# A two-layer transformer in one kernel: bias rows loaded group by group behind the first stores, later fetches spread over the first units

## The chip, the cores and the metric

The kernel runs on one core of a Trainium2 chip. TensorE (PE) multiplies matrices into eight PSUM banks; VectorE (DVE), ScalarE (ACT) and GpSimd (POOL) work elementwise; SyncE (SP) issues DMAs, and here GpSimd issues some as well. The engines run on their own and meet at semaphores. Each engine takes its instructions strictly in the order of the program, so whatever waits holds up all that stands behind it. The metric is the device time of one execution in microseconds (us); lower is better.

## What is computed

The input x has 4 batches of 1024 positions and 128 features. Four blocks follow each other, each with a residual:

```python
x = x + attention_a(layernorm(x))   # 16 heads of 8, softmax(q k^T / sqrt(8) - |i-j| * 0.5**h) v, biases
x = x + ffn(layernorm(x))           # 128 -> 512, 9 butterfly stages, gelu, 9 butterfly stages, -> 128
x = x + attention_b(layernorm(x))   # q, k, v through latents of 64 a head, rotary halves, causal
x = x + ffn(layernorm(x))           # the same weights again
```

A butterfly stage is linear: it mixes pairs of the 512 hidden features by 2x2 weights. The linear parts are folded into the weights once: the nine up stages into the 128x512 matrix `WUP`, the nine down stages into `WDNT`.

## The kernel before

**Units and steps.** Attention is done in units, one for each layer, batch (4) and group of four heads (4). A unit of the first layer has 16 steps, one of the second 12. A step takes 512 queries against 128 keys: PE computes scores (`scores`, L487, plus the tile of near distances, L470), ScalarE the exponentials (L647), PE the weighted sum of values (`weighted`, L509). In the same steps PE computes every score once more, with queries and keys exchanged (pieces, L542, 64 a unit), and DVE takes their maxima (L775). Pieces run 20 ahead of the next unit: before unit 0's first scores come 84 pieces, 64 of unit 0 and 20 of unit 1. When the maxima of a unit are complete they are transposed (`rows`, L552), DVE copies them to `MT` (L782), and SP writes them into a row of `QA` (`maxima`, L916, four DMAs): the scores of that unit wait for this (`maxed`).

**What a unit reads.** For each group of heads there is one part of `QA` (queries) and `KA` (keys). `load_unit` (L896 to L903) fills it with eight DMAs from scratch tensors in DRAM, `qs` and `ks`, in which queries and keys stand as high and low parts. The bias rows (distances between blocks) are further rows of `QA` and `KA`, the same for all batches of the first layer. They first go from the inputs to DRAM tensors `bias_q` and `bias_k`, and from there to the rows (L1032, L1034): 18 DMAs, 16 of 72 KB and two of 512 KB, that is 2.2 MB.

**The start.** Chunks of 512 positions are numbered (batch, half); in the plan they stand as (-1, b, j). For each: `start` (statistics, L232; POOL then raises the variance to the power -1/2, RS, L869), `norm` (L243), `normed` (a transposition), `query` twice (projection to q and k, then POOL computes the low parts, L877), `value`, and two `store`s to `qs` and `ks` (L249). Batch 0 is done ahead of everything; the six chunks of the other batches are spread over the steps of units 0 to 3, one from each ninth step on: `start` in step t = 1, 10, 19, ..., `norm` in t+5, queries in t+8 and t+9, stores in t+12 and t+13.

**The other work around the change.** `butterflies` is a generator on POOL: 18 stages, each with its weights loaded by POOL (L995) and some 6 to 12 operations (L973). `widen(n)` runs n of them; before, four run ahead, then one behind each `start` and `query` of the later chunks. `fetch_rows` loads the rows of x of batches 1 to 3 (L954), `fetch_stages` nine sets of weights of later blocks (L963). `fold` (L568) makes the second attention's weights from them, in PE instructions that stood in unit 1. The item `widen` lets PE transpose `WDNT` when POOL signals `widened` (L855).

**What sets the order.** The class `Plan` holds a list of items for each step, `early` (ahead of `weighted`) and `late` (behind it). All engines walk the same lists and take what is theirs. There is no clock: SP issues an item as soon as the items ahead of it are issued and its own semaphores allow. `early[-1]` is the list ahead of the first step. An item `load` waits until the batch's stores have landed (`first_stored`), and from unit 4 on until the last unit of that group has been used.

## Time and profile before

| | us |
|---|---|
| three runs | 1728.63, 1729.86, 1734.99 |
| median | 1729.86 |
| the profiled execution | 1736.84 |
| its span, first to last instruction | 1735.0 |

| engine | busy us | share of the span |
|---|---|---|
| PE | 1563.1 | 90% |
| DVE | 1220.5 | 70% |
| ACT | 950.3 | 55% |
| POOL | 247.6 | 14% |

The span is what the trace covers; 1.84 us of the profiled execution lie around it. Everything the change touches lies in the first 400 us. PE has almost nothing to do there before 76.8 us. The granted TensorE clock, in the view by window, is 0.50 from 47.8 to 154.6 us, that is its lower level of 1.2 GHz; from 154.6 to 209.0 us its mean is 0.93 of the upper one, 2.4 GHz. Times of the trace are counted from the span's start.

### The profile page before, as it was taken

The page shows a single profiled execution, that of the slowest core. Times are in us where ns is not written, and L with a number is a line of the kernel's source. Part 1 is how long each engine was busy: PE and PEld are TensorE (multiplying, and loading weights), DVE is VectorE, ACT ScalarE, POOL GpSimd, SP SyncE. Part 2 cuts the span into 40 slices and gives each one's busy share as a digit, 9 for nine tenths or more (in the row PEclk, how much of TensorE's full clock was granted, in tenths as well). Part 3 has the DMA queues.
Part 4 walks back from the last instruction along what each step waited for, and adds up shares of the span by engine and source line. Part 5 has one row for each costly group of instructions (what it writes and reads, how often), then busy time and mean ns, then how long its engine had stood idle before and what let it go on. Part 6 is the DMA issues. An engine that isn't in the chain of part 4 may idle for free.

```text
span 1735.0 us, 31179 instructions
## 1 busy us (share of the span) xinstructions
PE 1563.1 (90%) x12796; PEld 773.0 (45%) x12796; DVE 1220.5 (70%) x2574; ACT 950.3 (55%) x1146; POOL 247.6 (14%) x282
## 2 busy tenths in 40 slices
PE   1293989999999999999999999999999999999996
PEld 1141444444444444444444444545555555555534
DVE  1292778886788877888868886677756766786731
ACT  1002645665566665566665667455555555556563
POOL 2901674601100001100011000110000000000001
PEclk7556989999999999999999999899999999999998
DMA  8321123211010000100001000011001010000000
GB/s 179 124 85 41 51 77 109 79 57 50 14 63 26 27 24 16 64 22 22 19 31 54 29 28 32 28 63 40 33 27 41 38 39 24 36 31 30 9 2 12
DMA packets 32285, 77.03 MB, mean 44 GB/s; under 512 B 4768, under 2 KB 16304, under 8 KB 27616
## 3 DMA queue, kind: packets, MB, share of 16 engines
q1 hardware_dynamic: 29360, 65.08, 11.0%
q0 software_dynamic: 2784, 9.96, 1.8%
q8 instruction: 101, 1.65, 0.4%
q14 instruction: 40, 0.33, 0.1%
HBM read 55.10 MB, written 20.01 MB: 43 GB/s over the span
## 4 chain that ended last, share of the span: by engine, by line
PE 68%; DVE 14%; SPq 6%; ACT 4%; issue 4%; DMA 2%; POOL 2%; DVEq 0%; ACTq 0%; POOLq 0%
PE PS L509 19%; PE PS L542 17%; PE PS L487 10%; PE PS L470 7%; DVE MX L775 6%; PE PS L523 4%; PE PS L598 4%; PE PS L604 4%; ACT WORK L647 3%; PE PS L614 2%; DVE MXB L775 2%; SPq L963 1%; DMA ks<-SPL 1%; SPq L954 1%; PE PS L517 1%
## 5 line engine op out<-in xcount | busy, mean ns | idle before, releaser
L647 ACT ACTIVATE WORK<-PS 128x1024 f32<-128x1024 f32 (+3 forms) x896 | 787.2, 932 | 617.1 <-PE PS L470 443.0
L775 DVE TENSOR_REDUCE MX<-PS 128x1 f32<-128x512 f32 x1024 | 645.1, 684 | 220.1 <-PE PS L470 133.5
L542 PE MATMUL PS<-KA,QA 50*128 50x512 f32 (+3 forms) x1792 | 586.3, 469 | 91.9 <-DMA QA<-no_max 56.4
L775 DVE TENSOR_REDUCE MXB<-PS 128x1 f32<-128x512 f32 (+3 forms) x768 | 387.7, 552 | 150.1 <-PE PS L470 93.9
L542 PEld LDWEIGHTS PS<-KA,QA 50*128 50x128 f32 x1792 | 262.1, 191 | 495.5 <-issue 255.6
L509 PE MATMUL PS<-WORK,V 128*9 128x512 f32 (+3 forms) x3584 | 437.2, 560 | 0.0
L487 PE MATMUL PS<-QA,KA 50*128 50x512 f32 (+3 forms) x1792 | 340.3, 423 | 43.8 <-DMA QA<-MT 26.2
L487 PEld LDWEIGHTS PS<-QA,KA 50*128 50x128 f32 x1792 | 165.3, 188 | 128.9 <-ACT WORK L647 52.4
L869 POOL TENSOR_TENSOR RS<-VE,HALF 128x4 f32<-128x4 f32 x32 | 32.6, 1020 | 1121.2 <-DVE VE L239 1121.1
L470 PE MATMUL PS<-MASK,HALVES 64*128 64x128 bf16 x2048 | 177.1, 223 | 0.0
L470 PE MATMUL PS<-DIST,HALVES 64*128 64x128 bf16 x2048 | 169.9, 227 | 0.0
L973 POOL TENSOR_TENSOR WORK<-WORK 128x256 f32<-128x256 f32 (+1 forms) x158 | 126.9, 828 | 20.5 <-DMA WORK<-in_up_w 17.8
L470 PEld LDWEIGHTS PS<-DIST,HALVES 64*128 64x128 bf16 x2048 | 81.1, 99 | 91.4 <-issue 72.0
L470 PEld LDWEIGHTS PS<-MASK,HALVES 64*128 64x128 bf16 x2048 | 87.5, 96 | 40.1 <-issue 19.4
L509 PEld LDWEIGHTS PS<-WORK,V 128*9 128x9 f32 x3584 | 53.2, 88 | 78.3 <-issue 49.1
L737 DVE TENSOR_TENSOR X<-PS,X 128x512 f32<-128x512 f32 x32 | 22.1, 690 | 70.7 <-PE PS L604 59.9
L598 PE MATMUL PS<-WORK,WUP 128*128 128x512 f32 x128 | 63.6, 643 | 1.1 <-issue 1.1
L604 PE MATMUL PS<-WDN,WORK 128*128 128x128 f32 x512 | 62.3, 281 | 1.3 <-ACT WORK L685 1.3
L604 PEld LDWEIGHTS PS<-WDN,WORK 128*128 128x128 f32 x512 | 60.0, 196 | 3.8 <-issue 2.3
L685 ACT ACTIVATE WORK<-PS,BUP 128x512 f32<-128x512 f32 x64 | 43.7, 687 | 16.5 <-PE PS L598 16.4
L669 ACT COPY WORK<-PS 128x512 f32<-128x512 f32 x26 | 15.2, 586 | 58.2 <-PE PS L523 58.1
L523 PE MATMUL PS<-ID,OT 128*128 128x128 f32 x256 | 42.8, 291 | 0.2 <-DVE MXB L775 0.2
(88 smaller groups left out, 680.0 us busy)
## 6 DMA issues: line engine op xcount, KB each, us to landing
QA<-qs SPq DMA_DIRECT2D x128, 128.0 KB
KA<-ks SPq DMA_DIRECT2D x64, 256.0 KB
qs<-SPL SPq DMA_DIRECT2D x16, 512.0 KB, 3.6
ks<-SPL SPq DMA_DIRECT2D x16, 512.0 KB, 6.8
WORK<-in_up_w POOLq DMA_DIRECT2D x9, 512.0 KB, 8.5
WORK<-in_down_w POOLq DMA_DIRECT2D x9, 512.0 KB, 4.3
X<-in_x SPq DMA_DIRECT2D x4, 512.0 KB, 16.2
QA<-MT SPq DMA_DIRECT2D x128, 8.0 KB, 1.8
```

The source lines that it names most:

```text
L470: return pe.matmul(to, HALVES[head_rows(e, HALF_ROWS), f, :], block[head_rows(e, HALF_ROWS), f, :], start=False, stop=f == 1)
L487: mm = pe.matmul(score_banks(n)[:, e, lo:CH], KA[rows, g, pair, kb * P:(kb + 1) * P], QA[rows, g, pair, qc * CH + lo:(qc + 1) * CH], start ...
L509: mm = pe.matmul(PS[32 * h:32 * h + VW, OT_BANK, lo:CH], V[:, b, kb, (g * HG + h) * VW:(g * HG + h + 1) * VW], PR[:, t % 2, 2 * pair + e, ...
L523: mm = pe.transpose(bank_[:, t * P:(t + 1) * P], src(t), ID[:, :])
L542: mm = pe.matmul(bank_[:, 0:width], QA[rows, g, pair, qt * P:(qt + 1) * P], KA[rows, g, pair, half * CH:half * CH + width], start=True, st ...
L598: mm = pe.matmul(bank_, WUP[:, n * P:(n + 1) * P], xt, start=True, stop=True)
L604: mm = pe.matmul(bank_[:, t * P:(t + 1) * P], Buffers.gel[j][:, n * CH + t * P:n * CH + (t + 1) * P], WDN[:, n, :], start=(n == 0), stop=( ...
L614: mm = pe.matmul(bank_, WB[:, 2 * item[2] + item[3], :], xt, start=True, stop=True)
L647: nc.scalar.activation(PR[:, t % 2, 2 * pair:2 * pair + 2, lo:CH], score_banks(n)[:, :, lo:CH], ACT.Exp).then_inc(A.exp_done, 1)
L685: s = nc.scalar.activation(Buffers.gel[j][:, n * CH:(n + 1) * CH], bank_, ACT.Gelu, bias=BUP[:, n:n + 1])
L775: nc.vector.tensor_reduce(to, bank_[:, 0:width], AX_X, ALU.max).then_inc(free, 1)
L973: nc.gpsimd.tensor_tensor(dst, a, b, f).then_inc(bfly, 1)
```

## The change

1. `bias_rows(sp, g)` is new: the bias rows of one group in four DMAs. The item `("bias", g)` stands ahead of `("load", g)` of units 0 to 3. Only group 0's stand ahead of the first stores; `ATTENTION_LOADS` falls from 21 to 3, and the first piece of each group waits for `bias_in[g]`. The two halves of `KA` are now written by one DMA with a broadcast source, so there are 16 DMAs instead of 18.
2. Units 2 and 3 are no longer loaded ahead of the first step: unit 2 in `early[1]`, unit 3 in `late[15]`.
3. x of each batch is its own item and has its own semaphore: batch 1 ahead of the first step, batch 2 in step 6, batch 3 in step 22. The nine stage weights go to step 20.
4. Butterflies: six ahead instead of four, then one in t+1 and one in t+4 of each chunk's plan, none behind `query` any more.
5. `fold_in` and the two folds move from steps 16, 18 and 19 to steps 38, 40 and 41; `widen` from step 60 to 58. ScalarE's first `attended` copy waits for `widened`, since its buffer lies in the butterflies' working space.

```diff
-        x_in = sem("x_in")
+        x_in = sems("x_in", B)
...
+        bias_in = sems("bias_in", G)
...
-        ATTENTION_LOADS = 2 * (2 * G + 1) + 3
+        ATTENTION_LOADS = 3
+        BIAS_LOADS = 4
...
-                self.late[self.first[4] - 4] += [("widen", 0), ("widen", 1)]
-                self.late[self.first[1]] += [("fold_in",)]
-                self.late[self.first[1] + 2] += [("fold", 0)]
-                self.late[self.first[1] + 3] += [("fold", 1)]
+                self.late[self.first[4] - 6] += [("widen", 0), ("widen", 1)]
+                self.late[self.first[2] + 6] += [("fold_in",)]
+                self.late[self.first[2] + 8] += [("fold", 0)]
+                self.late[self.first[2] + 9] += [("fold", 1)]
...
+                ahead += [("bias", 0)]
                 for x in c:
                     ahead += [("store", x, 0), ("store", x, 1)]
-                ahead += [("load", 0), ("fetch", 0), ("load", 1), ("load", 2), ("load", 3), ("fetch", 1)]
+                ahead += [("load", 0), ("bias", 1), ("load", 1), ("fetch_rows", 1), ("butterflies", 6)]
                 self.early[-1] = ahead + self.early[-1]
+                self.early[1] += [("bias", 2), ("load", 2)]
+                self.late[6] += [("fetch_rows", 2)]
+                self.late[self.first[1] - 1] += [("bias", 3), ("load", 3)]
+                self.late[self.first[1] + 4] += [("fetch",)]
+                self.late[self.first[1] + 6] += [("fetch_rows", 3)]
...
                     self.late[t] += [("start", c)]
+                    self.late[t + 1] += [("butterflies", 1)]
+                    self.late[t + 4] += [("butterflies", 1)]
...
+                        if u < G:
+                            pe.wait_ge(bias_in[g], 16 * BIAS_LOADS)
...
+                        if c == (0, 0, 0):
+                            act.wait_ge(widened, 1)
...
-                dve.wait_ge(x_in if b else first_in, 16 * (B - 1) if b else 16 * FIRST_LOADS)
+                dve.wait_ge(x_in[b] if b else first_in, 16 if b else 16 * FIRST_LOADS)
...
-                if kind == "fetch" and item[1] == 1:
-                    widen(4)
+                if kind == "butterflies":
+                    widen(item[1])
...
-                if stage < 0 and b and kind != "norm":
-                    widen(1)
...
+        def fetch_rows(sp, b):
+            sp.dma_start(X[:, b * KT:(b + 1) * KT, :], x[b, :, :].rearrange("(t p) d -> p t d", p=P))\
+                .then_inc(x_in[b], 16)
+
+        def bias_rows(sp, g):
+
+            for e in range(2):
+                sp.dma_start(KA[head_rows(e, SPLIT + 2 * KT, R_SPLIT), g, :, :].bitcast(F32),
+                             bias_k.unsqueeze(1).broadcast_to([SPLIT + 2 * KT, 2, T])).then_inc(bias_in[g], 16)
+                sp.dma_start(QA[head_rows(e, 2 * KT, R_MAX), g, :, :].rearrange("r h t -> r (h t)").bitcast(F32),
+                             bias_q[e, :, g * 2 * T:(g + 1) * 2 * T]).then_inc(bias_in[g], 16)
```

The lists above hide what an engine meets in a row; three places show it. `MT` is the copy of the maxima, `no_max` the last DMA of half a load, `X` the rows of x.

SP ahead of the maxima of unit 0, in before: the end of the start, behind loads 2 and 3.

```order
L963 DMA O<-in_down_t 128x3072
L963 DMA UP<-in_up 128x40
L963 DMA SIGN<-in_sign 128x8
L963 DMA WOUT<-in_wout_a 128x128
L963 DMA WOUT<-in_wout_b 128x128
L963 DMA BOUT<-in_bout 128x128
L963 DMA UPB<-in_up_bias 128x4
L963 DMA FB<-in_b_con 128x128
L963 DMA FB<-in_down_bias 128x128
L916 DMA QA<-MT 1x16x128 x8
```

The same place of the change, from the bias rows of group 1 on:

```order
L975 DMA KA<-bias_k 18x2x1024
L977 DMA QA<-bias_q 16x2048
L975 DMA KA<-bias_k 18x2x1024
L977 DMA QA<-bias_q 16x2048
L909 DMA QA<-qs 16x1x2048 x2
L913 DMA KA<-ks 32x1x2048
L916 DMA QA<-no_max 2x2048
L909 DMA QA<-qs 16x1x2048 x2
L913 DMA KA<-ks 32x1x2048
L916 DMA QA<-no_max 2x2048
L969 DMA X<-in_x 128x8x128
L929 DMA QA<-MT 1x16x128 x4
```

Loads 2 and 3 and the nine stage weights no longer stand between load 1 and the maxima.

SP ahead of the maxima of unit 2, in before: the stores of batch 1, load 4, then the maxima.

```order
L249 DMA qs<-SPL 128x2x512
L249 DMA ks<-SPL 128x2x512
L249 DMA qs<-SPL 128x2x512
L249 DMA ks<-SPL 128x2x512
L896 DMA QA<-qs 16x1x2048 x2
L900 DMA KA<-ks 32x1x2048
L903 DMA QA<-no_max 2x2048
L896 DMA QA<-qs 16x1x2048 x2
L900 DMA KA<-ks 32x1x2048
L903 DMA QA<-no_max 2x2048
L916 DMA QA<-MT 1x16x128 x4
```

The same place of the change. Between the maxima of unit 1 and these rows stand two stores, the bias rows and load of unit 3, and seven of the nine stage weights:

```order
L986 DMA FB<-in_b_con 128x128
L986 DMA FB<-in_down_bias 128x128
L969 DMA X<-in_x 128x8x128
L251 DMA qs<-SPL 128x2x512
L251 DMA ks<-SPL 128x2x512
L909 DMA QA<-qs 16x1x2048 x2
L913 DMA KA<-ks 32x1x2048
L916 DMA QA<-no_max 2x2048
L909 DMA QA<-qs 16x1x2048 x2
L913 DMA KA<-ks 32x1x2048
L916 DMA QA<-no_max 2x2048
L929 DMA QA<-MT 1x16x128 x4
```

Here the late items have come to stand, between two sets of maxima.

POOL between the statistics of chunk (1,0) and the next chunk, in before: RS, a butterfly, the low part of the first query (SPL), a butterfly.

```order
L869 TENSOR_TENSOR RS<-VE,HALF 128x4
L973 TENSOR_TENSOR WORK<-WORK 128x256 x4
L973 TENSOR_TENSOR WORK<-WORK 128x16x16 x2
L973 TENSOR_TENSOR WORK<-WORK 1x256 x4
L973 TENSOR_TENSOR WORK<-WORK 1x16x16 x2
L995 DMA WORK<-in_up_w 128x1024
L877 TENSOR_TENSOR SPL<-SIN,SPL 128x512
L973 TENSOR_TENSOR WORK<-WORK 128x256 x4
L973 TENSOR_TENSOR WORK<-WORK 128x8x32 x2
L973 TENSOR_TENSOR WORK<-WORK 1x256 x4
L973 TENSOR_TENSOR WORK<-WORK 1x8x32 x2
```

The same place of the change, from the same RS on:

```order
L884 TENSOR_TENSOR RS<-VE,HALF 128x4
L996 TENSOR_TENSOR WORK<-WORK 128x256 x4
L996 TENSOR_TENSOR WORK<-WORK 128x4x64 x2
L996 TENSOR_TENSOR WORK<-WORK 1x256 x4
L996 TENSOR_TENSOR WORK<-WORK 1x4x64 x2
L1018 DMA WORK<-in_up_w 128x1024
L996 TENSOR_TENSOR WORK<-WORK 128x256 x4
L996 TENSOR_TENSOR WORK<-WORK 128x2x128 x2
L996 TENSOR_TENSOR WORK<-WORK 1x256 x4
L996 TENSOR_TENSOR WORK<-WORK 1x2x128 x2
L1018 DMA WORK<-in_down_w 128x1024
L892 TENSOR_TENSOR SPL<-SIN,SPL 128x512 x2
```

Both butterflies now stand between RS and the low parts, which follow each other directly.

## Rows read from the trace of the kernel before

**Rows 1.** The page: busy time of each engine, share of the span, instructions.
```profile
PE 1563.1 (90%) x12796; PEld 773.0 (45%) x12796; DVE 1220.5 (70%) x2574; ACT 950.3 (55%) x1146; POOL 247.6 (14%) x282
```

**Rows 2.** Timeline of PE: start us, us, work, [idle before <- what ended it].
```profile
76.79 0.80 PE L542 MATMUL PS<-KA,QA 50*128 50x512 f32 x2 [56.39 <-DMA QA<-no_max]
...
154.58 1.22 PE L487 MATMUL PS<-QA,KA 50*128 50x512 f32 x4 [25.87 <-DMA QA<-MT]
...
209.04 0.62 PE L487 MATMUL PS<-QA,KA 50*128 50x512 f32 x4
...
223.66 0.79 PE L542 MATMUL PS<-KA,QA 50*128 50x512 f32 x1 [8.85 <-DVE MX L775]
...
235.48 3.65 PE L568 MATMUL PS<-BD,O 128*128 128x32 f32 x32
...
242.49 1.85 PE L568 MATMUL PS<-BD,O 128*128 128x16 f32 x16
...
285.09 0.76 PE L487 MATMUL PS<-QA,KA 50*128 50x512 f32 x4
...
391.23 0.95 PE L523 MATMUL PS<-ID,WDNT 128*128 128x128 f32 x4 [2.57 <-POOLq L855]
```

**Rows 3.** Timeline of SP, which issues DMAs: start us, us until the last issue's end.
```profile
11.39 2.81 SPq L1032 DMA_DIRECT2D KA<-bias_k  x8
...
18.55 0.40 SPq L249 DMA_DIRECT2D qs<-SPL  x1
...
22.47 0.36 SPq L249 DMA_DIRECT2D ks<-SPL  x1
...
47.79 1.40 SPq L896 DMA_DIRECT2D QA<-qs  x2
...
102.43 2.13 SPq L896 DMA_DIRECT2D QA<-qs  x2
...
122.17 2.40 SPq L963 DMA_DIRECT2D O<-in_down_t  x1
...
141.07 7.19 SPq L963 DMA_DIRECT2D FB<-in_down_bias  x1
...
148.71 2.92 SPq L916 DMA_DIRECT2D QA<-MT  x4
...
204.00 2.40 SPq L916 DMA_DIRECT2D QA<-MT  x4
```

**Rows 4.** Timeline of DVE, columns as in PE's.
```profile
120.92 0.28 DVE L782 COPY MT<-PS 64x128 f32<-64x128 f32 x1
...
181.82 1.11 DVE L243 TENSOR_SCALAR COS<-X,MV,RS 128x128 f32<-128x128 f32 x4
...
217.33 5.68 DVE L243 TENSOR_SCALAR COS<-X,MV,RS 128x128 f32<-128x128 f32 x4 [4.00 <-POOL RS L869]
```

**Rows 5.** Busy time by window: us, each engine's busy us, clock, DMA share, GB/s.
```profile
76.80:128.70 51.90, 51.60 (x169) 24.71 (x169) 50.63 (x87) 0.00 (x0) 9.46 (x13) 0.50 0.27 92
```

**Rows 6.** DMA queues from 96 to 122 us: packets, MB, share of 16 engines.
```profile
q1 hardware_dynamic: 189, 1.39, 12.7%
```

**Rows 7.** DMA rate from 206 to 214 us, in 40 slices.
```profile
GB/s 471 410 162 226 95 98 10 77 420 399 399 399 410 410 379 440 379 440 379 440 266 92 0 0 0 0 0 0 0 0 0 0 0 0 0 0 0 0 0 0
```

**Rows 8.** DMA from 18 to 48 us: rate in 40 slices, then GpSimd's queue.
```profile
GB/s 126 137 131 350 0 0 0 11 44 63 109 191 281 298 276 159 208 191 470 120 101 57 57 57 60 104 101 248 400 396 254 224 229 235 227 232 227 229 210 5
...
q0 software_dynamic: 480, 1.58, 22.0%
```

**Rows 9.** Timeline of POOL, columns as in PE's.
```profile
168.38 1.03 POOL L869 TENSOR_TENSOR RS<-VE,HALF 128x4 f32<-128x4 f32 x1 [81.59 <-DVE VE L239]
...
169.39 9.61 POOL L973 TENSOR_TENSOR WORK<-WORK 128x256 f32<-128x256 f32 x12
...
250.05 4.79 POOL L973 TENSOR_TENSOR WORK<-WORK 128x256 f32<-128x256 f32 x6
```

**Rows 10.** Line 243, normalization: duration ns min/median/max, first and last start us.
```profile
L243 DVE TENSOR_SCALAR COS<-X,MV,RS x24: 333/344/3284, 181.8 to 358.5; 128x128 f32<-128x128 f32 x24
```

More of the change, by code:

```diff
@@ L282, in build @@
             stored = sems("stored", B)
-            BANKLESS = ("start", "norm", "store", "output", "load", "fetch", "fold_in", "rotation")
+            BANKLESS = ("start", "norm", "store", "output", "bias", "load", "fetch", "fetch_rows",
+                        "fold_in", "rotation", "butterflies")
             LOADS = 8
@@ L933, in side @@
                     load_unit(sp, u)
+                elif item[0] == "bias":
+                    bias_rows(sp, item[1])
+                elif item[0] == "fetch_rows":
+                    fetch_rows(sp, item[1])
                 elif item[0] == "fetch":
-                    (fetch_rows, fetch_stages)[item[1]](sp)
+                    fetch_stages(sp)
                 elif item[0] == "rotation":
@@ L949, in attention_sp @@
             sp.wait_ge(out_sem, 16 * NC * B)
-        def fetch_rows(sp):
-            for b in range(1, B):
-                sp.dma_start(X[:, b * KT:(b + 1) * KT, :], x[b, :, :].rearrange("(t p) d -> p t d", p=P))\
-                    .then_inc(x_in, 16)
+        def fetch_rows(sp, b):
[7 more added lines that the diff above has]
+                             bias_q[e, :, g * 2 * T:(g + 1) * 2 * T]).then_inc(bias_in[g], 16)
         def fetch_stages(sp):
```

7 lines of the change are left out of this document (removed).

## The prediction, made before the changed kernel was run

> **What bounds the kernel now.** I first read which engine fills the span: PE works 90% of it, and 1563.1 of the 1735.0 us [rows 1]. So a microsecond is won only where PE stands idle, or where it is kept from its next instruction. The second view is the timeline of PE. It names two long waits, both before the steady part: 56.39 us until 76.79, for the rows of the first load (QA<-no_max is its last transfer), and 25.87 us until 154.58, for QA<-MT, the running maxima of unit 0 [rows 2]. The third view is the timeline of SP, since SP issues both. The last of the four first stores is issued at 22.47, yet SP gets past the wait for their landing only at 47.79. Ahead of them stand 18 bias transfers, the first issued at 11.39 [rows 3]. Later the maxima are issued at 148.71, although DVE had copied them at 120.92 [rows 4]: loads 2 and 3 and nine stage transfers stood ahead in SP's order. Between the two waits PE runs 84 pieces from 76.79 to 128.7, where PE, at the lower clock, is busy for 51.60 of 51.90 us and DVE for 50.63 [rows 5]: a stage without slack, which the change leaves as it is.
>
> **Two prices that everything rests on.** A unit's load is slow: SP, whose queue is full by then, needs from 102.43 to 122.17 for the eight transfers of load 3, 19.7 us [rows 3]. From 96 to 122 us nothing but loads is under way, and it takes 12.7% of the 16 DMA engines, that is two of them [rows 6]. Stores use all: two of them alone move some 400 GB/s [rows 7]. While the first stores land, the queues move some 230 GB/s in the last ten slices, and about 60 for some slices before [rows 8]. The bias rows, 2.2 MB in 18 transfers, are work that the later stores don't meet.
>
> **Part A: bias rows behind the first stores.** Four of the 18 transfers (a quarter of the bytes) stay ahead. From 11.39 to 47.79 are 36.4 us. Of these the other traffic behind the first store (3.68 MB, below) needs 9.2 at 400 GB/s, and starting and landing some 2. That leaves 25 us for all bias rows, or 6.3 us a group (an estimate from [rows 3, 7, 8]). A group's rows are then through by about 19, when the first store is issued (18.55). From 20 on the queue holds the four stores (2.10 MB) and GpSimd's transfers (1.58 MB [rows 8]). At 400 GB/s this ends at 29.2; at the 230 GB/s of the last slices it ends at 36.0. I take 31 for the landing, near the first, because what slowed those slices (bias rows left on some of the engines) is gone. Load 0 then lands 29.0 us later, as in before (47.79 to 76.79): at 60.0 instead of 76.79. **-16.8 us**, between -11.8 and -18.6.
>
> **Part B: maxima of unit 0 ahead of loads 2 and 3.** SP now issues load 0, bias 1, load 1, one fetch of x, and then the maxima. Counted from the first piece, these are ready at 120.92 + 0.28 - 76.79 = 44.4 us. Bias 1 and load 1 are through at 6.3 + 19.7 + 2 = 28. From issue to scores took 5.87 us before (148.71 to 154.58), with stage transfers in the queue; the maxima land by 50.3, the last of the 84 pieces comes at 51.9. The wait goes: **-25.9 us**, at worst -22. Load 1 is due at the 65th piece, at 43.2, and is there at 28. So the first scores start at 60.0 + 51.9 = 111.9 instead of 154.6. I count on from there ("+").
>
> **Part C: butterflies moved off the first queries.** In before, the statistics of chunk (1,1) were stuck behind a butterfly of GpSimd (9.6 us of it, as at 169.39 [rows 9]); DVE waited 4.00 us for RS and then took 5.68 us for a normalization that takes 1.11 elsewhere, and PE stood 8.85 us until 223.66 [rows 2, 4]. Now the RS goes first and two butterflies follow. The wait of 4 us cannot come back there. But the normalization is five steps after the start, and GpSimd is then in the second of them. For chunk (1,0) this is sure: start to normalization took 168.38 to 181.82, 13.4 us, and two butterflies take 20. For (1,1) it is open: 9.6 + 4.8 us of them (the second is a shorter one of the down weights) against some 17. If one normalization is slowed as at 217.33, PE loses 8.85 - 4.00 = 4.9 us; I take 4.3, since DVE would lose 5.68 - 1.11 = 4.6 and PE has a little work ahead of it. -8.85 + 4.3 = **-4.5 us**, between -8.9 (no slowing) and +0.4 (two of 4.6).
>
> **Part D: a new wait before the scores of unit 2.** The loads that were early now come late, and each queue behind them moves. SP's order after the maxima of unit 1 is: two stores, bias 3, load 3, nine stage transfers, x of batch 3, two stores, load 4, and only then the maxima of unit 2. Before, the maxima of unit 1 were issued at 204.00 [rows 3], +49.4; now +53.7 with the 4.3 of part C. Add 2.4 for them and 1.1 and 2 for the issues of stores and bias rows; those take the DMA engines until about +65. Load 3: 19.7 to 22, to +86. The stages: SP took from 122.17 to 148.26 for them while a load of 19.7 us drained, so 6.4 us of their own, to +92.4. x: 0.5 MB at 400 GB/s, 1.3 us. Two stores and their landing, 4 us: +98. Load 4 and the maxima in the queue behind it: 22 us, and 5 from there to scores (5.87 in part B): **+125**. PE is there at 285.09 - 154.58 = +130.5 in before, less 8.85, plus 4.3, less the fold (3.65 + 1.85 us [rows 2], moved out of unit 1 into unit 2, where it costs the same): +120.5. So **+4.5 us**, between 0 and +16 (bias 3 or the stages twice as dear). No row shows a short copy behind a whole load. The nearest are SP's own: from 102.43 to 148.26 it could issue only as fast as the queue drained [rows 3], so I take it that the maxima queue as well. The Trainium skill (DMA: Bandwidth & Descriptors, section Queues, rings and completion order) says that each DMA engine consumes its descriptors in ring order. By it the 4.5 us stand; without it the wait would be nil.
> The pieces reach unit 2 at step 11 of unit 0, and unit 0 took 54.5 us for 16 steps (154.58 to 209.04 [rows 2]): load 2 is due at about +37. Issued at -3, with bias 2 ahead, it lands at +26. Load 3 is due as late in unit 1, near +100, and lands at +86. x of batch 1 is issued before the first scores, x of batch 2 behind load 2; both are early. All of these cost nothing while that slack of 10 us holds.
>
> **Part E: widen two steps earlier.** PE's transposition of WDNT waited 2.57 us because GpSimd's signal stood behind an RS [rows 2]. Now it stands ahead: **-2.6 us**, at best -5 with the slower granted clock that followed that idle time. ScalarE's added wait in the first `attended` has behind it the next exponentials, on which PE waits; but the signal's last predecessor on GpSimd is four steps earlier, so it costs nothing.
>
> The number of operations stays the same. SP issues 16 bias transfers instead of 18; at half a microsecond each, in a queue that waits, that is nothing.
>
> **Sum:** -16.8 - 25.9 - 4.5 + 4.5 - 2.6 = -45.3. The profiled execution took 1736.84 us, its span 1735.0; it becomes 1691.5. It stood 7 us above the median of the runs, so the median goes from 1729.86 to **1684.6 us**.
>
> **The rivals.**
> (1) No queueing before unit 2: part D is nil, because the chain to load 4 is shorter than I made it (bias 3 and the stages cheap), so that the maxima of unit 2 find the queue empty. 1684.6 - 4.5 = 1680.1, and with all of parts C and A at their good ends 1674. For it: behind the first scores the DMA engines have no backlog, and a bias group may then take less than 6.3 us. Against: the two loads in that chain take 20 us each whatever stands beside them.
> (2) Both normalizations are held. The trace has one multiply of 3284 ns where the median is 344 [rows 10], under a running butterfly. 8.85 is then given back whole: part C is +0.4, and 1684.6 + 4.9 = 1689.5. The Trainium skill (SBUF — State Buffer, section Who interferes with whom) says a `tensor_scalar` in a two-port mode and a GpSimd operation fully block one another. By that rule every normalization under a butterfly is held, which makes this rival the result; the trace's 5.68 against 1.11 us agrees for one case.
> (3) The stores do not come much sooner (landing at 36 or later, GpSimd's transfers taking their turns), and the chain of part D runs to +16: 1684.6 + 5.0 + 11.5 = 1701.
> (4) Slower. A bias group costs the queue the whole 25 us, not a quarter, because its few engines and rows set the time and not its bytes. Then part A is gone (+16.8), load 1 comes 3.5 us late (28 + 18.7 against 43.2), load 2 7.7 us (26 + 18.7 against 37), and the chain to unit 2 grows by 18.7 for bias 3; if the stages cost their 26.1 us of SP's time instead of 6.4, 19.7 more. 1684.6 + 16.8 + 3.5 + 7.7 + 18.7 + 19.7 = 1751.0. It decides from about 20 us per group. Against it: all 18 transfers together took no more than those 25 us.
>
> **How the numbers follow.** Forecast 0.45; rival (1) 0.18; (2) 0.15; (3) 0.18; (4) 0.02; others 0.02. The range holds the first three and most of (3): 1672 to 1703. A measurement of this kernel can tell 0.5% from no change, 8.6 us. Every case but (4) is far below 1721, so faster 0.96, same 0.02, slower 0.02.
>
> **What would show it.** SP gets past the first landing at about 31 (A). PE's first piece is near 60, with a wait named for the first load of about 39 us. No long wait for QA<-MT before the first scores, which start near 112 (B). A normalization of some 5 us at step 6 (C). PE waiting a few us for QA<-MT before unit 2, at about 237 (D). No wait before the transposition of WDNT (E). The forecast is wrong if the landing is later than 36, if PE waits for a load in unit 0 or 1, or if the wait before unit 2 passes 16 us.

## The result, and the profile after

| | before, us | after, us |
|---|---|---|
| median | 1730.74 (4 runs, 1728.63 to 1734.99) | 1709.07 (4 runs, 1702.85 to 1713.05) |
| the profiled execution | 1736.84 | 1710.92 |
| its span | 1735.0 | 1709.1 |

The medians lie 21.7 us apart. The ratio on record is 0.9855, with a 95% interval of 0.9829 to 0.9881: the changed kernel is faster, clear of the noise and by less than 2%. (The two differ a little, since the ratio is not that of the two medians; 0.9855 would be some 25 us.) The forecast was 46.1 us less than the median shown, 1684.6, and the range ended at 1703. The direction was right; the gain was less than half of what was forecast.

The page of the changed kernel, busy time of each engine, answers to [rows 1]:

```profile
PE 1571.4 (92%) x12796; PEld 776.8 (45%) x12796; DVE 1221.2 (71%) x2574; ACT 950.6 (56%) x1146; POOL 248.0 (15%) x282
```

PE has the same 12796 instructions and is busy 8.3 us longer. The timeline of SP in the changed kernel answers to [rows 3]:

```profile
11.54 0.35 SPq L975 DMA_DIRECT2D KA<-bias_k  x1
...
23.00 0.36 SPq L251 DMA_DIRECT2D ks<-SPL  x1
...
26.33 1.66 SPq L909 DMA_DIRECT2D QA<-qs  x2
...
106.20 2.47 SPq L929 DMA_DIRECT2D QA<-MT  x4
...
167.13 2.45 SPq L929 DMA_DIRECT2D QA<-MT  x4
...
173.39 1.35 SPq L909 DMA_DIRECT2D QA<-qs  x2
...
182.30 9.20 SPq L986 DMA_DIRECT2D WOUT<-in_wout_a  x1
...
202.52 4.16 SPq L969 DMA_DIRECT2D X<-in_x  x1
206.73 3.19 SPq L251 DMA_DIRECT2D qs<-SPL  x1
209.96 0.47 SPq L251 DMA_DIRECT2D ks<-SPL  x1
217.74 1.25 SPq L909 DMA_DIRECT2D QA<-qs  x2
...
224.78 2.45 SPq L929 DMA_DIRECT2D QA<-MT  x4
```

The first stores have landed at 26.33 instead of 47.79. The maxima of unit 0 are issued at 106.20, right after DVE has them. From 167.13 on stands the chain of part D: maxima of unit 1, load 3 (173.39), the stages, x, two stores, the wait for their landing until 217.74, load 4, the maxima of unit 2.

The timeline of PE answers to [rows 2] (start, us, work, idle before and what ended it):

```profile
61.77 0.80 PE L555 MATMUL PS<-KA,QA 50*128 50x512 f32 x2 [40.92 <-issue]
...
212.72 0.50 PE L555 MATMUL PS<-KA,QA 50*128 50x512 f32 x1 [0.19 <-DVE MX L790]
...
244.53 1.22 PE L498 MATMUL PS<-QA,KA 50*128 50x512 f32 x4 [12.06 <-DMA QA<-MT]
...
272.99 0.50 PE L555 MATMUL PS<-KA,QA 50*128 50x512 f32 x1 [0.89 <-DVE MX L790]
...
277.98 0.50 PE L555 MATMUL PS<-KA,QA 50*128 50x512 f32 x1 [0.81 <-DVE MX L790]
...
282.38 7.03 PE L581 MATMUL PS<-BD,O 128*128 128x32 f32 x32
...
293.56 1.96 PE L581 MATMUL PS<-BD,O 128*128 128x16 f32 x16
...
357.23 0.60 PE L534 MATMUL PS<-ID,WDNT 128*128 128x128 f32 x4
```

The waits of 25.87, 8.85 and 2.57 us are gone. There is a new one of 12.06 us before the scores of unit 2, and the first fold takes 7.03 us instead of 3.65. The windows of the changed kernel (us, each engine's busy us, granted clock, DMA share, GB/s) are the 84 pieces, unit 1 and unit 2:

```profile
61.77:113.70 51.93, 51.63 (x172) 25.30 (x173) 50.65 (x87) 0.00 (x0) 32.95 (x44) 0.50 0.29 83
172.90:246.00 73.10, 57.55 (x431) 24.62 (x427) 50.85 (x102) 37.77 (x44) 34.34 (x43) 0.90 0.48 142
246.00:317.10 71.10, 69.13 (x475) 33.51 (x475) 49.31 (x99) 38.59 (x46) 15.56 (x18) 0.84 0.14 52
```

and unit 2 of the kernel before:

```profile
285.10:340.50 55.40, 54.02 (x423) 23.13 (x419) 48.04 (x94) 36.91 (x44) 32.45 (x40) 1.00 0.26 88
```

The pieces take what [rows 5] showed, 51.9 us. Unit 2 takes 71.1 us instead of 55.4. It has 52 more PE instructions in it and 15.1 us more of PE's time, at a mean granted clock of 0.84 instead of 1.00: for part of the stretch PE ran at 1.2 instead of 2.4 GHz. The clock falls at 279.70, which is 2.7 us before the fold's first matmul, and after two short waits of PE for DVE (0.89 and 0.81 us, above):

```profile
246.00:279.70 33.70, 31.73 (x234) 13.35 (x234) 28.56 (x57) 22.08 (x26) 9.41 (x11) 0.96 0.19 75
279.70:282.38 2.68, 2.68 (x15) 0.49 (x13) 1.21 (x3) 1.17 (x2) 2.68 (x4) 0.50 0.49 196
```

To see where the gain goes I cut each profiled execution at the first exponential of each unit. The third row is how far the changed kernel is ahead at that point.

| first exponential of | unit 0 | 1 | 2 | 3 | 4 | 16 | end of span |
|---|---|---|---|---|---|---|---|
| before | 156.1 | 209.8 | 286.0 | 341.4 | 402.1 | 1071.5 | 1735.0 |
| after | 114.9 | 172.9 | 246.0 | 317.1 | 373.6 | 1041.4 | 1709.1 |
| ahead by | 41.2 | 36.9 | 40.0 | 24.3 | 28.5 | 30.1 | 25.9 |

The start gives 41 us. Units 0 and 1 add nothing, though two waits went there, and unit 2 gives back 15.7. In the second layer (from unit 16) the same instructions took 654 to 675 us in the profiled executions of this study, whatever the kernel, so single profiles differ by some us there.

### The profile page after: what moved, and what is told of

Read it like the earlier page. It is cut to its first block, busy times and chain, and to the rows that moved or that the text cites. A ratio compares the mean times of both kernels' runs of the same rounds, so it can differ in the third digit from the quotient of the medians.

```text
span 1709.1 us, 31178 instructions
## 1 busy us (share of the span) xinstructions
PE 1571.4 (92%) x12796; PEld 776.8 (45%) x12796; DVE 1221.2 (71%) x2574; ACT 950.6 (56%) x1146; POOL 248.0 (15%) x282
## 4 chain that ended last, share of the span: by engine, by line
PE 71%; DVE 18%; issue 5%; ACT 4%; DMA 2%; SPq 0%; POOL 0%; DVEq 0%; ACTq 0%
PE PS L520 19%; PE PS L555 18%; PE PS L498 10%; DVE MX L790 9%; PE PS L481 8%; PE PS L534 4%; PE PS L611 4%; PE PS L617 3%; ACT WORK L660 3%; PE PS L627 2%; DVE MXB L790 2%; PE PS L528 2%; DVE STATS L234 2%; DMA QA<-MT 1%; DVE WORK L245 1%
## 5 line engine op out<-in xcount | busy, mean ns | idle before, releaser
L498 PE MATMUL PS<-QA,KA 50*128 50x512 f32 (+3 forms) x1792 | 344.4, 426 | 31.2 <-ACT WORK L660 16.7
L684 ACT COPY WORK<-PS 128x512 f32<-128x512 f32 x26 | 15.2, 586 | 55.5 <-PE PS L534 55.4
```

What stands on the lines that cost most here:

```text
L498: mm = pe.matmul(score_banks(n)[:, e, lo:CH], KA[rows, g, pair, kb * P:(kb + 1) * P], QA[rows, g, pair, qc * CH + lo:(qc + 1) * CH], start ...
```

## The experiments

"Unit n" is the time from its first exponential to that of the next unit. Unit times are from the one profiled execution, medians are of all runs. The runs were made in sets, and the kernel before, repeated in each, had medians of 1730.7 to 1734.9 us. The changed kernel was run in the first set only. So a difference between two medians of different sets is uncertain by some us, and where it is small the unit times and the intervals of the ratios decide.

**e1: the bias rows alone.** The kernel before, with `bias_rows` ahead of each load, and nothing else moved:

```diff
+                ahead += [("bias", 0)]
                 for x in c:
                     ahead += [("store", x, 0), ("store", x, 1)]
-                ahead += [("load", 0), ("fetch", 0), ("load", 1), ("load", 2), ("load", 3), ("fetch", 1)]
+                ahead += [("load", 0), ("fetch", 0), ("bias", 1), ("load", 1), ("bias", 2), ("load", 2), ("bias", 3), ("load", 3), ("fetch", 1)]
```

> Edit on the kernel before: only the bias rows go group by group, each ahead of its load; loads 2 and 3, the fetches, the butterflies and the folds stay where they were. Theory: the landing comes at 26 us and the first piece at 61.8 us as in the changed kernel (76.8 before), but the maxima of unit 0 still stand behind three loads, three groups of bias rows and the stages: 61.8 + 3 x 20 + 3 x 2 + 8 = 136 us, where the pieces end at 114. First scores at about 137 instead of 154.6, so about 17 us faster: 1713. Rival (what the first stores win is lost again to the bias rows ahead of loads 1 to 3, at 6 us a group or more): scores near 150, 1726.

Measured: 1729.65 us (12 runs), ratio 0.9997 (0.9971 to 1.0023). PE's timeline in e1:

```profile
59.61 0.80 PE L547 MATMUL PS<-KA,QA 50*128 50x512 f32 x2 [36.70 <-issue]
...
153.26 1.22 PE L490 MATMUL PS<-QA,KA 50*128 50x512 f32 x4 [41.73 <-DMA QA<-MT]
```

Part A works: the first piece comes 17 us earlier. Nearly all of it goes into the wait for the maxima of unit 0, which grows from 25.87 to 41.73 us. This is the rival of the expectation, and SP's timeline shows how it comes about:

```profile
68.55 1.79 SPq L967 DMA_DIRECT2D KA<-bias_k  x1
...
76.14 4.08 SPq L901 DMA_DIRECT2D QA<-qs  x2
...
122.14 1.23 SPq L978 DMA_DIRECT2D O<-in_down_t  x1
```

From 68.55 the bias rows of group 2 hold SP until 76.14, that is 7.6 us, and those of group 3 from 96.45 to 103.68, that is 7.2. Load 3 is issued by 122.1, as in before, although load 0 started 19 us sooner: what the first stores won is spent ahead of loads 2 and 3, and behind them stand the same nine stage transfers. Alone the edit is worth nothing.

**e2: the other half alone.** The kernel before, with loads 2 and 3 and the stages later, and hence the folds in unit 2, as in the change. All bias rows stay ahead of the stores, x stays in one item, the butterflies as they were:

```diff
-                ahead += [("load", 0), ("fetch", 0), ("load", 1), ("load", 2), ("load", 3), ("fetch", 1)]
+                ahead += [("load", 0), ("fetch", 0), ("load", 1), ("widen4",)]
...
+                self.early[1] += [("load", 2)]
+                self.late[self.first[1] - 1] += [("load", 3)]
+                self.late[self.first[1] + 4] += [("fetch", 1)]
```

> Edit on the kernel before: loads 2 and 3 and the stage weights move behind the first maxima (and with the stages the folds, to steps 38 to 41, as in the changed kernel); bias rows, x, butterflies stay. Theory: the wait of 25.9 us for QA<-MT goes, first scores at 128.7 instead of 154.6; then the maxima of unit 2 queue behind load 4 (8 us here, since no bias rows stand ahead of load 3), and the fold in unit 2 costs some 10 us more than its own time in unit 1, so 8 to 14 us are left: about 1719. Rival (the later losses are not from moved transfers or the fold but from moved butterflies): the whole 25.9 us stay, 1705.

Measured: 1730.4 us (12 runs), ratio 0.9985 (0.9955 to 1.0015). The first exponential comes at 129.8, 26.3 us earlier, as part B had it. Units 0 to 3 then take 54.0, 80.5, 70.7 and 59.2 us where before takes 53.8, 76.2, 55.4 and 60.7. Units 1 and 2 lose 19.6 of the 26.3 us, with no wait for a maximum's DMA. PE waits 4.86 us for DVE in unit 1 and 3.44 in unit 2, the same two waits that e11 has below. That spoke for the fold's place as the eater.

**e3: load 4 behind the maxima of unit 2.** The changed kernel with load 4 in step 30:

```diff
-                    self.late[max(self.first[u - G + 1] - 1, self.batch_stored[1] + 2)] += [("load", u)]
+                    self.late[max(self.first[u - G + 1] - 1, self.batch_stored[1] + 2) if u > G else 30] += [("load", u)]
```

> Edit on the changed kernel: load 4 goes from step 25 to step 30, behind the maxima of unit 2 in SP's order. Theory 1 (the maxima queue behind load 4 on its two DMA engines): PE's wait of 12.1 us before unit 2 falls under 1 us, 1697, and if the lower clock of 13.65 us that follows that wait goes too, some 5 us more, 1692. Rival (the wait is for the maxima themselves, or load 4 is then too late for its pieces at step 43): the wait stays, or reappears in unit 2 with 10 us: 1709.

Measured: 1695.08 us (6 runs), ratio 0.9794 (0.9758 to 0.983), 14.0 us below the changed kernel. The wait of 12.06 us is gone and unit 1 falls from 73.1 to 60.4. So part D's mechanism is real and costs the whole of its wait: at the first exponential of unit 4 this kernel is 16.7 us ahead of the changed one.

**e4: the fold in unit 3.** The changed kernel, `fold_in` in step 48 and the folds in 50 and 51:

```diff
-                self.late[self.first[2] + 6] += [("fold_in",)]
-                self.late[self.first[2] + 8] += [("fold", 0)]
-                self.late[self.first[2] + 9] += [("fold", 1)]
+                self.late[self.first[3]] += [("fold_in",)]
+                self.late[self.first[3] + 2] += [("fold", 0)]
+                self.late[self.first[3] + 3] += [("fold", 1)]
```

> Edit on the changed kernel: the folds go from steps 38 to 41 (unit 2) to steps 48 to 51 (unit 3). Theory 2 (unit 2 took 71 instead of 55 us because the fold stands there in a stretch of lower clock: 9.0 instead of 5.5 us for it, and the rest of the stretch at half speed): unit 2 falls to about 58 and unit 3 rises from 56 to 62, so 5 to 8 us are won, 1702. Rival (the stretches of lower clock come from the wait before unit 2 and stay where they are; the fold costs 5.5 us anywhere): within 4 us of the changed kernel, 1706 to 1709.

Measured: 1699.64 us (6 runs), ratio 0.9812 (0.9781 to 0.9842), 9.4 us below the changed kernel. PE's timeline and the windows of units 2 and 3 in e4:

```profile
317.49 3.66 PE L581 MATMUL PS<-BD,O 128*128 128x32 f32 x32
...
323.54 1.96 PE L581 MATMUL PS<-BD,O 128*128 128x16 f32 x16
```

```profile
247.20:303.90 56.70, 55.15 (x427) 23.25 (x427) 47.47 (x96) 37.73 (x45) 15.56 (x18) 0.97 0.18 65
```

```profile
303.80:366.40 62.60, 61.33 (x490) 31.41 (x488) 47.55 (x98) 36.66 (x45) 18.09 (x19) 0.97 0.18 69
```

Without the fold unit 2 takes 56.7 us instead of 71.1, so there it cost 14.4. In unit 3 it costs 6.1 (62.6 against 56.5). The intervals of e4 and of the changed kernel overlap a little, so the 9.4 us are not exact; the units give 8.3.

**e5: both.**

> Edit on the changed kernel: both edits of the two last experiments (load 4 in step 30, folds in unit 3). Theory (two separate losses, the wait for the maxima behind load 4 and the fold in a stretch of lower clock): they add up, 14 + 9 us below the changed kernel's 1709, 1686. Rival (the lower clock in unit 2 follows from the wait, so one edit cures both): no better than the better of the two, 1695.

Measured: 1685.3 us (6 runs), ratio 0.9738 (0.9705 to 0.9772), 23.8 us below the changed kernel. 14.0 and 9.4 add up, within the noise. This kernel, without the wait and with the fold in unit 3, is where the forecast had put the change.

**e6: the butterflies back.** The changed kernel with `widen(4)` ahead and one behind each `start` and `query`:

> Edit on the changed kernel: only the butterflies go back (four ahead, one behind each start and query of the later chunks). Theory (part C): PE waits 8.9 us at step 15 for a normalization behind RS and a butterfly, and a stretch of lower clock follows; the normalization of step 6 takes 1.1 instead of 3.9 us. Unit 0 gets 3 us shorter, unit 1 is longer by 9 to 14, of which up to 12 are hidden by the wait for the maxima before unit 2: 1709 + 2 = 1711, between 1706 and 1720. Rival (moving the butterflies is what lost time in units 0 and 2): 1700 or less.

Measured: 1706.73 us (6 runs), ratio 0.987 (0.9835 to 0.9905). Its DVE shows the stall of [rows 4] again, and one that before didn't have:

```profile
176.41 5.69 DVE L245 TENSOR_SCALAR COS<-X,MV,RS 128x128 f32<-128x128 f32 x4 [4.01 <-POOL RS L882]
...
216.02 5.03 DVE L245 TENSOR_SCALAR COS<-X,MV,RS 128x128 f32<-128x128 f32 x4 [0.74 <-POOL RS L882]
```

PE waits 23.4 us for DVE there against 13.0 in the changed kernel, but no longer for the maxima of unit 2. Units 0 and 1 together take 131.6 us against 131.1. What part C wins in front of that wait, the wait takes: in the changed kernel part C was worth nothing that can be measured. One loss came back with the butterflies: `fold_in`'s two multiplies took 4.05 us under one, and unit 2 took 76.7 us instead of 71.1. The medians do not show these 5.6 us.

**e7: GpSimd's first transfers behind load 0.**

```diff
+            pool.wait_ge(A.loaded[0], 16 * A.LOADS)
             pool.dma_start(YW[:, 0, :], w_exp).then_inc(ffn_in, 16)
```

> Edit on the changed kernel: GpSimd's first transfers (weights, 1.5 MB) wait until load 0 has landed. Theory (load 0 took 35.4 us from landing to first piece, instead of 29.0 in before, because its transfers stood behind GpSimd's for 5 us and then shared their two engines with them): first piece at about 26.3 + 20 + 4 = 51 instead of 61.8; 8 to 10 us faster if GpSimd is not late afterwards, 1700. Rival (the bias rows of group 1, issued right behind, are what slows load 0): first piece at 58 or later, 1706.

Measured: 1699.06 us (4 runs), ratio 0.9825 (0.9787 to 0.9863), 10.0 us below the changed kernel. The first piece comes at 52.41 instead of 61.77, with the landing at 26.30 in both: load 0 lasts 26.1 instead of 35.4 us. The sooner load is clear: the other kernels with the same start and narrow loads have their first piece at 60.1 to 63.6. What it is worth in the end is less so. Unit 0 grows from 58.0 to 62.3 us, at the first exponential of unit 4 this kernel is 4.9 us ahead, and the intervals of the two ratios overlap.

**e8: wide loads.** The changed kernel with each load as 14 DMAs whose outermost dimension is 8 or 16 rows, instead of 8 with a broadcast dimension of two outermost. For `KA`:

```diff
-                sp.dma_start(KA[head_rows(e, R_SPLIT), g, :, :].rearrange("r h t -> r (h t)").bitcast(F32),
-                             ks[layer][b:b + 1, :, :, heads, :].rearrange("a s d h t -> a (s d) (h t)")
-                             .broadcast_to([SPLIT, SPLIT * DH, 2 * T])).then_inc(A.loaded[g], 16)
+                for a in range(SPLIT):
+                    sp.dma_start(KA[head_rows(e, SPLIT * DH, a * SPLIT * DH), g, :, :]
+                                 .rearrange("r h t -> r (h t)").bitcast(F32),
+                                 ks[layer][b, :, :, heads, :].rearrange("s d h t -> (s d) (h t)"))\
+                        .then_inc(A.loaded[g], 16)
```

> Edit on the changed kernel: each unit's load is written as 14 transfers without a broadcast outermost dimension (8 or 16 rows each) instead of 8, the same bytes. Theory (a load takes 20 us because it runs on two DMA engines): a load now takes 4 to 9 us, bounded by the issue of 14 transfers. First piece at about 26.3 + 9 + 3 = 38 instead of 61.8, no wait for the maxima before unit 2 (12.1 us): 1709 - 23 - 12 = 1674; with the lower clock behind the wait gone too, 1668. Rival (the rows of one group lie in few partitions, and that sets the rate, however many engines take part): loads at 20 us as before, 1709, or more through the longer issue.

Measured: 1680.92 us (6 runs), ratio 0.9706 (0.9675 to 0.9736). SP's DMA queue in e8 from 30 to 50 us, while loads 0 and 1 are under way (packets, MB, share of 16 engines):

```profile
q1 hardware_dynamic: 962, 2.04, 74.3%
```

Where [rows 6] had 12.7%, this is 74.3% (bias rows and rows of x are under way here besides the loads). The share is not the rate: here the queue moves 2.04 MB in 20 us, some 102 GB/s, and in [rows 6] 1.39 MB in 26 us, some 53 GB/s. Six times the engines' time is used for twice the rate. So the expectation of 4 to 9 us for a load missed: from the landing at 26.83 to the first piece load 0 takes 22.6 us. PE's first pieces are at 49.39 instead of the 38 expected, the wait for the maxima of unit 2 is gone (unit 1 takes 61.5 us), and the fold still makes unit 2 65.4.

**e9: wide loads and the fold in unit 3.**

> The changed kernel with two edits: each load as 14 DMAs of whole rows (as in the run with wide loads, 1680.9 us) and the folds in unit 3 (fold_in in step 48, folds in 50 and 51). Theory (the two causes of the missing gain are separate): the fold costs 6 us in unit 3 (62.6 against 56.5, in the run that only moved it) and gives back what unit 2 lost, 65.4 to about 56: the time is 1680.9 - 9.4 + 6.1 = 1677.6 by the units, and 1671 by the medians (moving the fold gave 9.4 and 9.8 us in two pairs). Rival (with fast loads the granted clock stays up in unit 2 anyway, or falls elsewhere): 1681 and a unit 2 above 62 us. Beats both kernels if either holds.

Measured: 1674.88 us (6 runs), ratio 0.966 (0.9624 to 0.9696), the lowest median of this study (the intervals of e8, e10 and e15 overlap with its own). Unit 2 is at 55.1 us; unit 3 takes 66.9, so the fold costs 10 there this time, at a clock of 0.90.

**e10: the same with GpSimd held as in e7.**

> The same with GpSimd's first transfers behind load 0. Theory (load 0's packets wait behind GpSimd's transfers, some 5 us, whatever the load's form): first piece at about 44 instead of 49.4 us, median 5 us under that of the kernel without the hold. Rival (wide loads have packets enough for all sixteen DMA engines and don't wait): same median, first piece at 49.

Measured: 1680.76 us (6 runs), ratio 0.9684 (0.9649 to 0.972). The first piece does come earlier, at 43.73 against 46.02 in e9, but unit 0 takes 63.6 instead of 58.5 us, and the intervals overlap. With wide loads the hold brings nothing that can be measured. Load 0 lasted 15.8 us here; it lasted 17.3 in e9, 20.8 in e15 and 22.6 in e8, which start alike, so the first piece is a little sooner.

**e11: the fold moved alone.** The kernel before, with nothing but the three items of the fold in steps 38, 40 and 41:

> The kernel before with the folds alone moved from unit 1 to the changed kernel's steps 38, 40 and 41 in unit 2. Theory (the place is the cause: in unit 2 the fold's long DVE copy and its small matmuls let the granted clock fall, worth 14.4 us there against 6 us where it is harmless): unit 1 falls from 76.2 to about 70 us, unit 2 grows from 55.4 to about 70 us, a granted clock below 0.9 in unit 2, median about 8 us above before, 1739. Rival (the fall needs what else the change put there, the butterflies and the later chunk work): unit 2 about 61 us, median 1731, same as before.

Measured: 1752.92 us (6 runs), ratio 1.0117 (1.0076 to 1.0158): 18 us slower, twice what I had expected. Both units lose. In the kernel before, the two DVE operations that matter took:

```profile
225.34 0.23 DVE L745 TENSOR_TENSOR UP<-UP,SIGN 128x8 f32<-128x8 f32 x2
...
260.02 1.95 DVE L243 TENSOR_SCALAR COS<-X,MV,RS 128x128 f32<-128x128 f32 x4
```

DVE's and GpSimd's timelines in e11:

```profile
256.56 5.03 DVE L243 TENSOR_SCALAR COS<-X,MV,RS 128x128 f32<-128x128 f32 x4 [0.76 <-POOL RS L869]
...
316.32 4.02 DVE L745 TENSOR_TENSOR UP<-UP,SIGN 128x8 f32<-128x8 f32 x2
```

```profile
256.51 4.74 POOL L973 TENSOR_TENSOR WORK<-WORK 128x256 f32<-128x256 f32 x6
...
316.90 4.83 POOL L973 TENSOR_TENSOR WORK<-WORK 128x256 f32<-128x256 f32 x6
```

and PE's:

```profile
262.24 0.79 PE L542 MATMUL PS<-KA,QA 50*128 50x512 f32 x1 [4.96 <-DVE MX L775]
...
321.55 0.79 PE L542 MATMUL PS<-KA,QA 50*128 50x512 f32 x1 [3.44 <-DVE MX L775]
326.69 7.04 PE L568 MATMUL PS<-BD,O 128*128 128x32 f32 x32
```

In before the normalization at 260.02 came late in its butterfly (256.78 to 261.63) and took 1.95 us. Without the fold ahead of it, it starts 3.5 us earlier, as a butterfly of 4.74 us begins, and takes 5.03; PE loses 4.96. So taking the fold out of unit 1 shortens it by nothing: it grows from 76.2 to 78.9 us. In unit 2 the two tiny multiplies of `fold_in`, 128x8, take 4.02 us under a butterfly where in before they took 0.23; PE waits 3.44, and the fold then runs in 7.04 instead of 3.65 us. Unit 2 grows from 55.4 to 74.3.

**e12: wide loads alone**, on the kernel before:

> The kernel before with loads as 14 DMAs of whole rows, nothing else. Theory (both gains of the change, a first piece 15 us and first scores 26 us earlier, remedied loads whose packets went to few DMA engines): load 0 lasts about 15 us instead of 29, first piece at about 62 us; loads 1 to 3 pass the queue fast and the write of MT waits for nothing, first scores at about 115 us; median 1731 - 14 - 26 = 1691. Rival (what stands ahead of MT's write is bound by the nine stage sets and the rows of x, not by the loads): only the first 14 us, partly taken up by the wait for MT, 1717 to 1725.

Measured: 1696.37 us (6 runs), ratio 0.9772 (0.9732 to 0.9812). PE's timeline in e12:

```profile
61.99 0.80 PE L542 MATMUL PS<-KA,QA 50*128 50x512 f32 x2 [40.72 <-DMA QA<-no_max]
...
116.21 1.71 PE L487 MATMUL PS<-QA,KA 50*128 50x512 f32 x4 [0.90 <-ACT WORK L647]
```

This edit alone beats the whole change. All four loads, x and the nine stage transfers, in the old order, are issued by 101.0, before the maxima are ready: SP issues those at 106.42 and the wait of 25.87 us is gone. On top of wide loads the change seems to be worth something still: 0.9706 for e8 against 0.9772 is 0.7%, or 11 us, with intervals that just meet, and at the first exponential of unit 4 e8 is 13.2 us ahead of e12.

**e13 and e14: which part of the fold.** The changed kernel with `fold_in` alone moved to step 28 (e13), or the folds alone moved to steps 50 and 51 (e14).

> The changed kernel with fold_in alone moved from step 38 to step 28 (unit 1); the folds stay in steps 40 and 41. Theory M (the folds' small matmuls let the granted clock fall): unit 2 stays at about 70 us with a clock near 0.85 there, median 1708. Theory D (DVE's copies of the weights delay the maxima, PE idles, and that lets it fall): unit 2 about 62 us (56 and the 6 of the folds), median 1700.

> The changed kernel with fold_in in step 38 as it is and the two folds in steps 50 and 51 (unit 3). Theory M: unit 2 about 57 us at a clock of 1.00, unit 3 about 62 us, median 1700, as in the run that moved both. Theory D: unit 2 stays above 65 us with a lower clock, unit 3 about 62, median 1710.

Measured: e13 1711.24 us (4 runs), ratio 0.9851 (0.9798 to 0.9903); e14 1701.83 us (4 runs), ratio 0.9806 (0.9773 to 0.984). Unit 2 of e13, then units 2 and 3 of e14:

```profile
248.10:314.90 66.80, 65.64 (x475) 30.24 (x470) 47.73 (x94) 38.48 (x46) 15.56 (x18) 0.87 0.15 55
```

```profile
244.10:303.20 59.10, 56.71 (x428) 24.25 (x427) 49.02 (x99) 37.81 (x45) 15.64 (x18) 0.94 0.20 73
303.20:370.20 67.00, 65.73 (x488) 34.11 (x487) 46.97 (x93) 36.72 (x44) 18.11 (x19) 0.90 0.17 64
```

Unit 2 takes 71.1 us with both, 66.8 with the folds alone, 59.1 with DVE's part alone, 56.7 (e4) with neither. So the folds themselves (48 matmuls, and two copies by ScalarE of 0.59 and 0.27 us) are 10 to 12 us of the 14.4, and DVE's part 2.4 to 4.3. Theory M is right in where the larger part lies. The matmuls need 5.5 us at the upper clock [rows 2]. The rest fits the lower clock in their stretch, in which all of PE's other work runs too. An estimate from the windows above: a mean clock of 0.84 over 71.1 us costs 11.4 us, 0.97 over the 56.7 us of e4 costs 1.7, and the difference with the 5.5 is 15.2, against 14.4 measured. That the matmuls themselves let the clock fall is not shown. In e13 it fell at 285.90, 3.7 us after the first of them, in e9 2.3 us after; in the changed kernel it fell before them, and in e4 it stayed up until both folds were through. Where the clock stays up (e4) they cost 6.1 us, where it falls (e9 and e14, with 0.90 in unit 3) 10.

**e15: wide loads and the fold in unit 1**, stage weights fetched in step 10:

> The changed kernel with wide loads, the stage weights fetched in step 10 instead of 20, and the fold in unit 1 (fold_in in step 26, folds in 28 and 29). Theory (PE has idle time in unit 1 that a fold can fill): unit 1 grows by less than 4 us from 60.3, units 2 and 3 are about 55 and 57, median 1668 against 1675 with the fold in unit 3. Rival (with fast loads unit 1 has no idle time left, and the fold costs there what it does in unit 2, 10 to 15 us): unit 1 at 70 to 75 us, median 1680 or more.

Measured: 1680.53 us (6 runs), ratio 0.9682 (0.9653 to 0.971). Unit 1 takes 68.7 us instead of the 60.3 of e9, units 2 and 3 55.2 and 56.5. The fold costs 8.4 us in unit 1, between the two answers expected, but the median is that of the rival. In the kernel before, taking it out of unit 1 won nothing (e11), since a normalization then met a butterfly. So that it looked free there was owed, at least in part, to its neighbours and not to room in unit 1.

## Why the prediction was wrong, and where it was right

**Parts A and B: right.** The landing is at 26.33 (31 forecast), the first piece at 61.77 (60.0), the first scores near 113.7 (111.9), without a wait. Together they give 41.2 us of the 42.7. Two errors of part A cancel: the stores landed 4.7 us sooner, and load 0 took 35.4 instead of 29.0 us. That load had been carried over from before, where GpSimd's first transfers were over when it started; e7 shows that they are the cause. So the first piece came within 1.8 us of the forecast partly by luck. One reading in part B was off and did no harm: load 1 was due at the 65th piece, +38.6 in before; the +43.2 is the transposition of the maxima at 119.99. That neither half is worth anything alone (e1, e2) the prediction doesn't say. Its sum hides it, because B was counted as the whole wait of before, which in e1, where the maxima stayed where they were, grew by 15.9 us. The price of 6.3 us for a group of bias rows was near: 7.6 and 7.2 in e1.

**Part C: right in the stall, worthless in the time.** The 8.85 us are gone, and two normalizations are slowed instead of one, by 2.8 and 1.7 us. DVE's timeline in the changed kernel:

```profile
141.04 3.94 DVE L245 TENSOR_SCALAR COS<-X,MV,RS 128x128 f32<-128x128 f32 x4
...
176.32 2.79 DVE L245 TENSOR_SCALAR COS<-X,MV,RS 128x128 f32<-128x128 f32 x4
```

Rival (2) in full did not come: both normalizations were held, but 2.8 and 1.7 us are not twice 4.6. The one at 141.04 was through while its train of butterfly operations (139.18 to 148.80) still ran, so a hold need not last as long as the butterfly. But the wait of part D was longer than forecast, and all that PE won ahead of it, C's part among it, it waited there (e6). PE came to the scores of unit 2 at +118.7 (+120.5 forecast).

**Part D: the right wait, mis-sized: +4.5 forecast, 12.06 us measured.** The chain against its terms, from the first scores on: maxima of unit 1 issued at +53.4 (forecast +53.7); the last stage and x issued by +89 (+92.4 to +94); load 4 at +104.0 (+98); scores at +130.8 (+125). The failed term is "two stores and their landing, 4 us": it was 11.0. SP came to the stores at 206.73 (+93.0, against +93.7 by the forecast's terms), issued the second at 209.96, and got past their landing only at 217.74. In these 11 us 2.29 MB were moved, of which the two stores are 1.05 and GpSimd's transfers 0.58, and x and the last stages were issued just ahead. That the stores queued behind these, as the maxima do behind a load, is the likely reason; no run tests it. From load 4 to the scores it took 26.8 us against the 27 forecast, so the maxima do wait behind a whole load. This agrees with the ring order that the prediction quotes from the Trainium skill, and e3, with load 4 behind them, takes the wait away. It gives the price: 14.0 us by the medians, 12.7 in unit 1.

**The fold: the step that failed most.** "The fold (3.65 + 1.85 us, moved out of unit 1 into unit 2, where it costs the same)" is wrong at both ends. Out of unit 1 it won nothing in the kernel before (e11: that unit even grew by 2.7 us). In unit 2 it cost 14.4 us (e4) or 18.9 (e11) instead of 5.5, because the mean granted clock of that unit fell from 1.00 to 0.84 (0.82 in e11), and in part because `fold_in`'s multiplies met a butterfly. The prediction priced the clock nowhere but in part E, though [rows 5] shows PE at the lower level and a stretch's clock in one column. No rival held this term, and the range, which ended at 1703, left no room for it; rival (3), at 1701, comes nearest, and of its two mechanisms one (the chain) was in the right direction.

**Part E: right.** There is no wait ahead of the transposition at 357.23, and unit 3 is 4.2 us shorter, within the 2.6 to 5 forecast. Not all of it is part E's: e2 and e12, which still have the wait of 2.57, take 59.2 us for unit 3, against 60.7 before and 56.5 here.

**The sum.** In the profiled executions, from the forecast -45.3: +1.5 (A and B), +6.1 at unit 2's start (the gain there is 40.6 us, where the steps give 48.2), +10.2 for the fold in unit 2 (15.7 instead of 5.5), -1.6 in unit 3, -1.6 in units 4 to 15, +4.2 in the second layer, where no step of the change lies. That is -26.5, against -25.9 measured; the 0.6 between them is that unit 2's start is read from PE's scores in one term and from the first exponential in the others. e5 takes away the wait and the fold's place and is at 1685.3, 0.7 us from the forecast. This confirms the two causes together. It does not confirm the forecast, which had 4.5 us of the wait in it and the fold in unit 2; that the two agree so closely is in part luck.

What stays open: why the clock falls around the fold in some places and not in others. The trace shows the level, not the reason, and e9 and e4 differ with the same fold in the same step.

## What to carry to other kernels

Before moving transfers around a slow DMA, ask why it is slow: 12.7% of the DMA engines in [rows 6] was the finding, and giving the loads an outermost dimension that spreads them won 38 us without moving anything (e12). The Trainium skill (DMA: Bandwidth & Descriptors, section Rules for kernel authors) says that an outermost broadcast dimension of size c confines the DMA to at most c engines; [rows 6] (two of 16) and e8 (74.3%) agree. How much faster the transfer then is has to be measured: here it was twice, not six times. A piece of work that is moved has to be priced at both ends in the clock and the neighbours of that place, and a wait that is removed is worth only what the next one leaves: A and B were each worth nothing alone.

## What the runs showed of the hardware

- A DVE operation of 128x8 elements, two of them, took 4.02 us beside a GpSimd operation and 0.23 without; a `tensor_scalar` of 128x128 x4 took 2.79 to 5.69 us where it ran beside such operations at length, against 1.11. The Trainium skill (SBUF — State Buffer, section SBUF: two separate sides) says that a DVE operation with two SBUF inputs and a GpSimd one that reads SBUF exclude each other for a whole instruction; the 128x8 multiply agrees in that it was held. It does not tell for how long: in e11 the first multiply ended only with the fourth of the GpSimd operations (3.95 us), while in the changed kernel, also beside a butterfly, the same pair took 1.39 us.
- What a group of small matmuls costs depends on the granted clock where it stands: the same 48 instructions of the fold took 5.5 us in one place and 9.0 in another, and the unit around them grew by 6 us with the clock at 0.97 and by 10 at 0.90; with `fold_in`'s multiplies under a butterfly as well it grew by 19 (e11).
- More DMA engines at work did not mean as much more rate: 74.3% of them moved 102 GB/s in e8, 12.7% moved 53 GB/s before.
- Transfers of GpSimd issued shortly before a load that goes to two DMA engines made it last 35.4 instead of 26.1 us (e7); a load spread over many lasted 15.8 us with these transfers held (e10) and 17.3 to 22.6 with them beside it (e9, e15, e8).
